# Attention on one core: TensorE's units regrouped from turns of one to turns of two

## The chip, the cores and the metric

The kernel runs on one core of a Trainium2 chip. The metric is the device time of one execution in microseconds (us), median of several runs. The profile is of one further execution.

## The reference

Input: x of 4 sequences x 1024 positions x 128 channels. Three stages follow one another:

```python
x1  = layernorm(x + ssm(x))   # diagonal state-space mixer
a   = x1 + attn(x1)           # layernorm, causal depthwise conv of 3, qkv, rope, 16 heads of
                              # 8 channels, causal softmax over 1024 keys, projection
f   = a + moe(a)              # layernorm, argmax router, 4 experts, silu(gate) * value
out = layernorm(x1 + f)       # everything in float32
```

The change is in the attention: for each sequence and head, scores = q k^T / sqrt(8), a causal mask, softmax over the keys, and the product with the values.

## The kernel before, in words

**Groups.** The attention works on 16 groups `n` (4 sequences x 4 groups of 4 heads). Each group passes through three kinds of TensorE work.

- *Maxima*: 40 units, in 20 pairs (`MAXU`, `max_pair`, line 769, masks line 779). Unit = one block of 128 queries against up to 512 keys, for one head or two. Each unit fills one PSUM bank, and VectorE (DVE) reduces it to the row maximum (`reduce_unit`, line 1364). A pair holds an even and an odd head, which lie in the two halves of the array's rows. Units on the diagonal end with a mask product for both banks of the pair, and only then is the pair announced to DVE. The banks are 5, 6 and 7, used in rotation by the list `RING`; `take_bank` makes TensorE wait until the user three places earlier in `RING` has been read. Three other users have a place in `RING`: `MAXIMA` (the turning of the group's row maxima, `turn_max`), `OUT_0` and `OUT_1` (the turning of the two halves of a finished group's output, `turn_out`, line 637, which DVE then normalises at lines 1378 and 1381). `RING` has 43 users and is filled up with two empty places to 45.
- *Exponentials*: 20 units (`EXPU`, `exp_unit`, line 794, masks line 801), transposed scores of up to 512 queries for 2 or 4 heads, in two banks; two such pairs of banks (0 to 3) alternate. ScalarE (ACT) takes the exponential into `pT` (line 1126). The row maximum enters as additional rows of the product, which SyncE's queue writes into `qs` from `m_neg` (line 543) after ACT negated it (`negate_max`, line 1093).
- *Value products*: `weigh`, line 821, 8 matmuls of 128 rows and 32 columns of the array, into bank 4. Exponential units of two heads are weighed in twos (the first call of the two returns at once), units of four heads one by one. ACT copies each finished half (`copy_out`, line 1100).

**Rounds.** `step(n, ...)` is one round of TensorE: the maxima of group `n`, beside the last `TAILU` exponential units of group n-2 and then the first `HEAD` of group n-1 (`HEAD = 13`, `TAILU = 7`). The round has 20 turns `k`; each issues one exponential unit, one maxima pair, a turning if one is due (`turn_max` at k = 1, `turn_out` at k = 5 and 12), and the value products of the unit two turns back. In the trace's terms a round's sequence is: exponential (E), maxima pair (M), E, M, value products (W), E, M, E, M, W, and so on, with a W after each turn where units of four heads are weighed.

Rounds 1 to 3 are written out, rounds 4 to 15 run in a hardware loop of three passes with four rounds each, and rounds 16 and 17 hold what is left of the last two groups, without maxima. In these two, and behind them, TensorE also does the following work of the layer (`beside`: projection, router), interleaved by hand through the tables `AT_O` to `AT_R`. ACT and DVE run the same steps in their own order, with waits on semaphores. Every engine executes its own instructions in the order written.

Of the kernel before, what the change touches and what calls it, by code (L numbers as in the profile page):

```python
# [31 lines left out]
NB = 4  # L32
# [140 lines left out]
def layer_kernel(nc, const, x, log_a, b_w, c_w, d_vec, ln1_w, ln1_b, ln2_w, ln2_b, conv_w,  # L173
                 attn_w, proj_w, router_w, expert_wv, expert_proj, out):
    ctx = ExitStack()
    with ctx:
# [126 lines left out]
        tail = rc("tail", [P, NE], U32)  # L303
# [144 lines left out]
        HALF0 = sum(1 for e in EXPU if e[0] == 0)  # L448


        HEAD = 13
        TAILU = NEU - HEAD
        LAST = NEU + TAILU

# [2 lines left out]

        MAXIMA, OUT_0, OUT_1 = "maxima", "out 0", "out 1"
        RING = []
        for k in range(NEU):  # L460
            RING += [2 * k, 2 * k + 1] + {1: [MAXIMA], 5: [OUT_0], 12: [OUT_1]}.get(k, [])
        RING += [None] * (-len(RING) % 3)
        assert len(RING) % 3 == 0

        AFTER_0, AFTER_1 = RING[RING.index(OUT_0) + 1], RING[RING.index(OUT_1) + 1]

        def ring_bank(what):
            return 5 + RING.index(what) % 3
# [164 lines left out]
        def _(pe):  # L633
# [203 lines left out]
            def beside(at):  # L837

                for b in range(NB):
                    if at == AT_O[b]:  # L840
                        turn_o(b)
                    if at == AT_P[b]:
                        project(b)
                    if at == AT_Z[b]:
                        turn_normal(b)
                    if at == AT_L[b]:
                        logits(b)
                    if at == AT_R[b]:
                        count_before(b)
# [47 lines left out]
            def step(n, mb, g, maxima=True, tail=True, head=True, at=None):  # L897


                lo, lo_g = n - 2, (g + 2) % 4  # L900
                hi, hi_g = n - 1, (g + 3) % 4
                for k in range(TAILU + (HEAD if head else 0)):
                    if k < TAILU and tail:
                        exp_unit(lo, lo_g, HEAD + k)
                    if k >= TAILU:
                        exp_unit(hi, hi_g, k - TAILU)
                    if maxima:
                        max_pair(n, mb, g, k)
                    if at is not None:
                        beside(at + k)  # L910
                    if k == 1 and head:

                        if maxima:
                            take_bank(n, MAXIMA)
                        else:
                            pe.wait_ge(s_on, 2 * (n - 2))
                        turn_max(hi, (g + 1) % 2, ring_bank(MAXIMA) if maxima else 5)
                    if k == 5 and tail:
                        if maxima:
                            take_bank(n, OUT_0)  # L920
                        elif head:
                            pe.wait_ge(s_mn, n)
                        else:
                            pe.wait_ge(s_on, 2 * lo)
                        turn_out(lo, 0, ring_bank(OUT_0) if maxima else 5)
                    if k == 12 and tail:
                        if maxima:
                            take_bank(n, OUT_1)
                        else:
                            pe.wait_ge(s_on, 2 * lo + 1)  # L930
                        turn_out(lo, 1, ring_bank(OUT_1) if maxima else 5)

                    if k - 2 < TAILU:
                        if tail:
                            weigh(lo, lo_g % 2, HEAD + k - 2)
                    else:
                        weigh(hi, hi_g % 2, k - 2 - TAILU)

            for k in range(NMU // 2):
                max_pair(0, 0, 0, k)  # L940
# [87 lines left out]
        def _(act):  # L1028
# [100 lines left out]
            def step(n, tail=True, head=True, at=None):  # L1129
                for k in range(TAILU + (HEAD if head else 0)):  # L1130
                    if k < TAILU and tail:
                        exp_unit(n - 2, HEAD + k)
                    if k >= TAILU:
                        exp_unit(n - 1, k - TAILU)
                    if at is not None:
                        beside(at + k)
                    if k == 2 and head:
                        negate_max(n - 1, not tail, ring_bank(MAXIMA) if at is None else 5)
                    if k == TAILU + 1 and tail:
                        copy_out(n - 2, 1)  # L1140
                    if k == TAILU + HALF0 + 1:
                        copy_out(n - 1, 0)
# [70 lines left out]
        def _(dve):  # L1213
# [262 lines left out]
                V.tensor_copy(dest[:, b, :], rank[:, :]).then_inc(s_dest, 1)  # L1476

            for at in range(AT_END):
                if at in (5, 12, NEU + 5, LAST):
                    n = 4 * NB - 2 if at < NEU else 4 * NB - 1  # L1480
                    normalise(n, NB - 1, n % 4, 0 if at % NEU == 5 else 1)
                for b in range(NB):
                    if at == AT_P[b]:
                        add_and_normalise(b)
                    if at == AT_L[b]:
                        pick_experts(b)
                    if at == AT_R[b]:
                        choose_rows(b)
                if at == AT_R[2]:

                    chain.link(V.memset(zrow[:, :, :], 0.0))
                    V.tensor_copy(zrow[:, :, D:DI].bitcast(U32), con(C_IDZ, 2 * NE).unsqueeze(2)
                                  ).then_inc(s_zrow, 1)
# [205 lines left out]
```

## Time and profile before

| | us |
|---|---|
| median of 3 runs | 994.25 (992.12 to 996.21) |
| the profiled execution | 998.35 |
| its span, first to last instruction | 996.5 |
| matmuls busy | 801.5 (80% of the span) |
| DVE busy | 607.9 (61%) |
| ACT busy | 432.7 (43%) |
| 320 exponentials, line 1126 | 290.6 |
| maxima matmuls, line 769 | 214.4 |
| value products, line 821 | 169.7 |
| exponential matmuls, line 794 | 156.4 |

Instructions of one engine overlap in part, so a busy time is a union. The end of a matmul is modelled; a start is observed. The attention fills the time from about 176 to about 792 us.

### The profile page before, as it was taken

What the parts mean: (1) busy time and instruction counts of PE and PEld (TensorE: products, weight loads), DVE (VectorE), ACT (ScalarE), POOL (GpSimd) and SP (SyncE); (2) the same over time, 40 slices, a digit from 0 to 9 for tenths busy, and PEclk for the clock granted to TensorE, in tenths of its full rate; (3) what the DMA queues carried; (4) which work ended last, traced back from release to release, by engine and by line L of the source; (5) the groups of instructions that cost most, each with busy time, mean ns of one, the idle gap of its engine ahead of it and who ended that gap; (6) DMA issues with size and microseconds to landing.
All of it is one profiled execution on the core that took longest, in us unless ns stands there. A gap on an engine that the chain in (4) does not pass through costs nothing.

```text
span 996.5 us, 18711 instructions
## 1 busy us (share of the span) xinstructions
PE 801.5 (80%) x6121; PEld 447.6 (45%) x6122; DVE 607.9 (61%) x1347; ACT 432.7 (43%) x575; POOL 140.7 (14%) x133
## 2 busy tenths in 40 slices
PE   1767966789999999989999988999888762999950
PEld 1643833344444444444444434444454461666640
DVE  4567576777777777757777757777633343333327
ACT  2010035025555555545555546655655320555533
POOL 5112213100000000000000000000004426233232
PEclk9877977559999999989999989999977755999985
DMA  3013105420552022112202201200000001111123
GB/s 126 1 43 109 59 0 170 127 44 2 108 100 43 15 45 47 31 18 46 37 12 45 46 19 30 46 3 3 2 2 22 22 21 54 37 41 42 41 88 101
DMA packets 26302, 46.06 MB, mean 46 GB/s; under 512 B 5664, under 2 KB 19024, under 8 KB 24176
## 3 DMA queue, kind: packets, MB, share of 16 engines
q1 hardware_dynamic: 23792, 39.48, 17.5%
q0 software_dynamic: 2176, 4.48, 1.4%
q10 hardware_dynamic: 256, 1.05, 0.4%
q8 instruction: 50, 0.82, 0.4%
q14 instruction: 28, 0.23, 0.1%
HBM read 28.59 MB, written 15.49 MB: 44 GB/s over the span
## 4 chain that ended last, share of the span: by engine, by line
PE 65%; DVE 14%; issue 10%; ACT 4%; POOL 2%; DMA 2%; ACTq 1%; SPq 1%; DVEq 0%; POOLq 0%
PE ps L821 15%; PE ps L769 12%; PE ps L794 9%; PE ps L980 6%; PE ps L637 5%; PE ps L779 5%; DVE mx L1364 4%; DVE mxb L1364 4%; PE ps L998 3%; PE ps L801 3%; PE ps L711 2%; POOL h_sorted L1643 1%; PE ps L871 1%; DVE hc L1322 1%; DVE zz L1424 1%
## 5 line engine op out<-in xcount | busy, mean ns | idle before, releaser
L1126 ACT ACTIVATE pT<-ps 128x1024 f32<-128x1024 f32 (+1 forms) x320 | 290.6, 938 | 257.5 <-PE ps L801 176.9
L1364 DVE TENSOR_REDUCE mx<-ps 128x1 f32<-128x512 f32 (+2 forms) x448 | 272.1, 647 | 111.0 <-PE ps L779 74.6
L769 PE MATMUL ps<-ks,qs 64*128 64x512 f32 (+3 forms) x768 | 214.4, 424 | 44.4 <-DVE mxb L1364 18.3
L821 PE MATMUL ps<-pT,vs 128*32 128x512 f32 (+3 forms) x1536 | 169.7, 516 | 0.0
L794 PE MATMUL ps<-qs,ks 64*128 64x512 f32 (+3 forms) x768 | 156.4, 426 | 6.1 <-issue 6.1
L769 PEld LDWEIGHTS ps<-ks,qs 64*128 64x128 f32 x768 | 102.8, 198 | 102.9 <-DVE mx L1364 51.5
L794 PEld LDWEIGHTS ps<-qs,ks 64*128 64x128 f32 x768 | 71.5, 191 | 137.2 <-issue 88.0
L1364 DVE TENSOR_REDUCE mxb<-ps 128x2 f32<-128x256 f32 (+2 forms) x192 | 106.7, 598 | 34.1 <-PE ps L779 29.9
L779 PE MATMUL ps<-mask_q,half_b 64*128 64x128 bf16 (+1 forms) x768 | 87.3, 253 | 0.0
L1619 POOL COPY vs<-v_all 128x288 f32 (+1 forms) x16 | 7.2, 456 | 507.3 <-PE ps L821 507.2
L980 PE MATMUL ps<-w_exp,hT_t 128*128 x144 | 69.5, 606 | 1.5 <-ACT hT_t L1163 1.5
L1522 DVE TENSOR_TENSOR act_v<-ps,gate 128x512 f32<-128x512 f32 x36 | 24.9, 692 | 69.8 <-PE ps L980 69.8
L801 PE MATMUL ps<-mask_k,half_b 64*128 64x128 bf16 (+1 forms) x768 | 64.9, 246 | 0.0
L711 PE MATMUL ps<-hc,w_qk 128*128 128x512 f32 x32 | 26.1, 962 | 27.2 <-DVE hc L1322 19.1
L821 PEld LDWEIGHTS ps<-pT,vs 128*32 128x32 f32 x1536 | 30.8, 109 | 38.1 <-issue 31.2
L1655 POOL DMA_INDIRECT y_rows<-y_row,y_id x36 | 34.5, 958 | 88.0 <-DVE y_row L1535 70.2
L1643 POOL DMA_INDIRECT h_sorted<-zz,dest x32 | 30.9, 966 | 100.0 <-DVE dest L1476 91.5
L779 PEld LDWEIGHTS ps<-mask_q,half_b 64*128 64x128 bf16 x768 | 33.7, 99 | 17.3 <-issue 10.3
L1170 ACT ACTIVATE gate<-ps 128x512 f32<-128x512 f32 x36 | 21.5, 597 | 42.4 <-PE ps L980 42.4
L998 PE MATMUL ps<-w_exp,act_T 128*128 x288 | 38.2, 276 | 0.8 <-DVE y_row L1535 0.7
L998 PEld LDWEIGHTS ps<-w_exp,act_T 128*128 128x128 f32 x288 | 35.0, 192 | 1.3 <-issue 1.3
L980 PEld LDWEIGHTS ps<-w_exp,hT_t 128*128 128x128 f32 x144 | 25.1, 195 | 20.3 <-issue 20.3
(189 smaller groups left out, 803.4 us busy)
## 6 DMA issues: line engine op xcount, KB each, us to landing
qs<-q_parts SPq DMA_DIRECT2D x60, 128.0 KB
ks<-k_parts SPq DMA_DIRECT2D x120, 64.0 KB
q_parts<-part SPq DMA_DIRECT2D x8, 512.0 KB
k_parts<-part SPq DMA_DIRECT2D x8, 512.0 KB
h_row<-h_sorted SPq DMA_DIRECT2D x36, 64.5 KB, 1.8
xt<-in_L_attn_x_dram SPq DMA_DIRECT2D x4, 512.0 KB, 4.7
w_exp<-in_L_ffn_expert_wv_dram SPq DMA_DIRECT2D x4, 512.0 KB, 9.3
yg<-y_rows SPq DMA_DIRECT2D x4, 512.0 KB, 4.1
```

Source lines behind the costliest of these rows:

```text
L637: return nc.tensor.transpose(out_, in_, ident[0:k, 0:k])
L711: last = mm(ps[:, 4 * u + at + h, :], w[:, k * D:(k + 1) * D], hc[u][:, 512 * h:512 * h + 512], start=True, stop=True)
L769: last = mm(ps[:, ring_bank(2 * k + r), a * nk:(a + 1) * nk], qs[g][rows(h, KZ), h // 2, t * P:(t + 1) * P], ks[g][rows(h, KZ), h // 2, k0 ...
L779: last = mm(o, half_b[rows(r, 64), c, :], mask_q[rows(r, 64), c, :].unsqueeze(1).broadcast_to([64, m, P]), start=False, stop=(c == 1), ski ...
L794: last = mm(ps[:, pair + bank, col:col + nq], ks[g][rows(h, KZ), h // 2, j * P:(j + 1) * P], qs[g][rows(h, KZ), h // 2, q0:q0 + nq], start ...
L801: last = mm(o, half_b[rows(r, 64), c, :], mask_k[rows(r, 64), c, :].unsqueeze(1).broadcast_to([64, m, P]), start=False, stop=(c == 1), ski ...
L821: last = mm(ps[VW * h:VW * h + VW, OBANK, q0 - 512 * half:512], vs[par][:, j, h, :], pT[u % 4][:, at:at + nq], start=(j == 0), stop=(j == ...
L980: mm(ps[:, 2 * s2 + v, :], hT_t[s2][:, :], w_exp[:, e, v * DFF:(v + 1) * DFF], start=True, stop=True).then_inc(s_gv, 1)
L998: last = mm(ps[:, YBANK, 0:D], act_T[s2][:, f, :], w_exp[:, e, at:at + D], start=(f == 0), stop=(f == FT - 1))
L1126: A(pT[k % 4][:, 0:w].rearrange("p (r q) -> p r q", r=2), ps[:, pair:pair + 2, 0:w // 2], ACT.Exp, scale=SCALE).then_inc(s_ex, 1)
L1364: V.tensor_reduce(to[:, heads[0] % 2, at:at + m, col], ps[:, ring_bank(idx), 0:m * nk].rearrange("p (h k) -> p h k", h=m), AX_X, ALU.max). ...
L1643: G_.indirect_dma_start(out=h_sorted, out_offset=bass.IndirectOffsetOnAxis(ap=dest[:, b, r:r + 1], axis=0), in_=zz[b % 2][:, r, :], in_off ...
```

## The change

A round becomes ten turns `i` of two units each: maxima pair 2i, exponential units 2i and 2i+1, maxima pair 2i+1, any turning that is due, and the value products of units 2i-2 and 2i-1. So the order M E E M W takes the place of E M E M W. `HEAD` becomes 12, so that both parts of a round are even. The turnings move: `turn_max` behind maxima pair 3 (it was behind pair 1), `turn_out` behind pairs 5 and 15 (they were behind 5 and 12); `RING` follows, with the same 43 users and two empty places. DVE normalises right after the unit ahead of the turning in `RING` instead of after the unit behind it. The numbers of instructions stay as they were.

```diff
-        HEAD = 13
+        HEAD = 12
         TAILU = NEU - HEAD
 ...
         RING = []
-        for k in range(NEU):
-            RING += [2 * k, 2 * k + 1] + {1: [MAXIMA], 5: [OUT_0], 12: [OUT_1]}.get(k, [])
+        TURNS = NEU // 2
+        AT_MAX, AT_OUT0, AT_OUT1 = 1, 2, 7
+        for i in range(TURNS):
+            RING += [4 * i, 4 * i + 1, 4 * i + 2, 4 * i + 3]
+            RING += {AT_MAX: [MAXIMA], AT_OUT0: [OUT_0], AT_OUT1: [OUT_1]}.get(i, [])
         RING += [None] * (-len(RING) % 3)
 ...
-        AFTER_0, AFTER_1 = RING[RING.index(OUT_0) + 1], RING[RING.index(OUT_1) + 1]
+        AFTER_0, AFTER_1 = RING[RING.index(OUT_0) - 1], RING[RING.index(OUT_1) - 1]
 ...
-                for k in range(TAILU + (HEAD if head else 0)):
-                    if k < TAILU and tail:
-                        exp_unit(lo, lo_g, HEAD + k)
-                    if k >= TAILU:
-                        exp_unit(hi, hi_g, k - TAILU)
+                for i in range(TURNS if head else TAILU // 2):
                     if maxima:
-                        max_pair(n, mb, g, k)
+                        max_pair(n, mb, g, 2 * i)
+                    for k in (2 * i, 2 * i + 1):
+                        if k < TAILU and tail:
+                            exp_unit(lo, lo_g, HEAD + k)
+                        if k >= TAILU:
+                            exp_unit(hi, hi_g, k - TAILU)
+                    if maxima:
+                        max_pair(n, mb, g, 2 * i + 1)
                     if at is not None:
-                        beside(at + k)
-                    if k == 1 and head:
+                        beside(at + 2 * i)
+                        beside(at + 2 * i + 1)
+                    if i == AT_MAX and head:
 ...
-                    if k == 5 and tail:
+                    if i == AT_OUT0 and tail:
 ...
-                    if k == 12 and tail:
+                    if i == AT_OUT1 and tail:
 ...
-                    if k - 2 < TAILU:
-                        if tail:
-                            weigh(lo, lo_g % 2, HEAD + k - 2)
-                    else:
-                        weigh(hi, hi_g % 2, k - 2 - TAILU)
+                    for k in (2 * i - 2, 2 * i - 1):
+                        if k < TAILU:
+                            if tail:
+                                weigh(lo, lo_g % 2, HEAD + k)
+                        else:
+                            weigh(hi, hi_g % 2, k - TAILU)
 ...
-                    if k == 2 and head:
+                    if k == 2 * AT_MAX + 1 and head:
                         negate_max(n - 1, not tail, ring_bank(MAXIMA) if at is None else 5)
 ...
-                if at in (5, 12, NEU + 5, LAST):
+                if at in (2 * AT_OUT0 + 2, 2 * AT_OUT1 + 2, NEU + 2 * AT_OUT0 + 2, LAST):
                     n = 4 * NB - 2 if at < NEU else 4 * NB - 1
-                    normalise(n, NB - 1, n % 4, 0 if at % NEU == 5 else 1)
+                    normalise(n, NB - 1, n % 4, 0 if at % NEU == 2 * AT_OUT0 + 2 else 1)
```

## Rows read from the trace of the kernel before

**Rows 1.** The page's part 4, the chain that ended last: shares by engine.

```profile
PE 65%; DVE 14%; issue 10%; ACT 4%; POOL 2%; DMA 2%; ACTq 1%; SPq 1%; DVEq 0%; POOLq 0%
```

**Rows 2.** The waits, 240 to 717 us: total us, times, longest us.

```profile
PEld ps L769 <- DVE mx L1364: 33.2, 81, 0.8
...
PEld ps L769 <- DVE mxb L1364: 27.7, 38, 1.4
...
PEld ps L769 <- DVE o_all L1381: 9.5, 14, 0.7
```

**Rows 3.** Timeline of DVE: start us, duration; three rounds' last step (combining the maxima).

```profile
545.42 0.17 DVE L1369 TENSOR_TENSOR mx<-mx,mxb 128x16 f32<-128x16 f32 x1
...
579.05 0.18 DVE L1369 TENSOR_TENSOR mx<-mx,mxb 128x16 f32<-128x16 f32 x1
...
616.94 0.18 DVE L1369 TENSOR_TENSOR mx<-mx,mxb 128x16 f32<-128x16 f32 x1
```

**Rows 4.** Timeline, one turn of two units: start us, us, engine, line, what, idle before.

```profile
540.14 0.50 PE L794 MATMUL ps<-qs,ks 64*128 64x512 f32 x2
...
540.48 0.39 PE L769 MATMUL ps<-ks,qs 64*128 64x512 f32 x2
...
540.71 0.39 PE L794 MATMUL ps<-qs,ks 64*128 64x512 f32 x2
...
540.91 1.29 DVE L1364 TENSOR_REDUCE mx<-ps 128x1 f32<-128x512 f32 x2 [0.59 <-PE ps L769]
540.94 0.39 PE L769 MATMUL ps<-ks,qs 64*128 64x512 f32 x1
...
541.65 0.50 PE L769 MATMUL ps<-ks,qs 64*128 64x512 f32 x1 [0.32 <-DVE mx L1364]
...
542.21 1.07 PE L821 MATMUL ps<-pT,vs 128*32 128x512 f32 x8
...
543.21 0.50 PE L794 MATMUL ps<-qs,ks 64*128 64x512 f32 x2
```

**Rows 5.** Timeline, where one round goes over into the next.

```profile
543.87 0.48 PE L794 MATMUL ps<-qs,ks 64*128 64x512 f32 x2
544.10 1.29 DVE L1364 TENSOR_REDUCE mxb<-ps 128x1 f32<-128x512 f32 x2 [0.54 <-PE ps L779]
...
545.44 0.52 PE L769 MATMUL ps<-ks,qs 64*128 64x128 f32 x4 [1.09 <-DVE mxb L1364]
```

**Rows 6.** Windows: length, busy PE, PEld, DVE, ACT, POOL; then PEclk, DMA, GB/s.

```profile
511.76:545.42 33.66, 31.04 (x297) 14.82 (x297) 24.83 (x47) 19.17 (x24) 0.45 (x1) 1.00 0.20 35
...
580.00:585.00 5.00, 4.22 (x26) 1.84 (x26) 0.76 (x2) 1.02 (x1) 0.00 (x0) 0.50 0.02 7
```

**Rows 7.** Timeline of TensorE: a turning, value products of 384 columns, a masked pair.

```profile
532.82 0.65 PE L637 MATMUL ps<-cst,oT 128*128 128x128 f32 x4 [0.18 <-DVE mxb L1364]
...
533.40 0.85 PE L821 MATMUL ps<-pT,vs 128*32 128x384 f32 x8
...
534.19 0.50 PE L794 MATMUL ps<-qs,ks 64*128 64x512 f32 x2
...
551.52 0.42 PE L769 MATMUL ps<-ks,qs 64*128 64x384 f32 x2
...
551.88 0.42 PE L794 MATMUL ps<-qs,ks 64*128 64x384 f32 x2
```

**Rows 8.** Timeline of DVE: a normalisation and the reduction behind it.

```profile
535.56 0.24 DVE L1378 RECIPROCAL rden<-ps 128x16 f32<-128x16 f32 x1
...
536.16 0.68 DVE L1364 TENSOR_REDUCE mx<-ps 128x1 f32<-128x512 f32 x1
```

**Rows 9.** Timeline: issue of the negated maxima.

```profile
550.29 1.30 SPq L543 DMA_DIRECT2D qs<-m_neg  x2
```

**Rows 10.** Timeline: the first product that reads them.

```profile
557.95 0.50 PE L794 MATMUL ps<-qs,ks 64*128 64x512 f32 x2
```

**Rows 11.** DMA issues: count, KB each, median us to landing.

```profile
h_row<-h_sorted SPq DMA_DIRECT2D x36, 64.5 KB, 1.8
```

## The prediction

> **What bounds the kernel now.** I read the chain that ended last first: TensorE holds 65% of it, VectorE (DVE) 14% [rows 1]. So TensorE's sequence sets the time and DVE interrupts it. Where it does so is in the list of waits. In the 477 us of attention rounds, weight loads of the maxima (L769) stood 33.2 + 27.7 + 9.5 = 70.4 us in 133 waits, all for DVE to empty a bank [rows 2]. The timeline gives the beat: DVE's last step of a round comes at 545.42, 579.05 and 616.94, so a plain round takes 33.63 us, and one with the hardware loop's jump 37.89 [rows 3]. Within a plain round DVE is busy 24.83 of 33.66 us and ACT 19.17 [rows 6]: neither is full, yet TensorE waits. The reason is the spacing.
>
> **How a wait arises.** Take two units of before [rows 4]. Exponential product E at 540.14, maxima pair M at 540.48, E at 540.71, M again at 540.94: the two pairs begin 0.46 us apart. DVE starts on the first pair at 540.91, 0.43 after it began, and needs 1.29 / 2 = 0.645 per bank. With three banks, the second bank of the second pair is the first bank of the first, free at 541.555; its matmul starts at 541.65, that is 0.10 later. Unhindered it would have run beside its partner at 540.94. The mask products and the value products W (542.21) come behind it, and the next E at 543.21. Before the following pair, W and E leave DVE a gap of over a microsecond, in which TensorE asks nothing of it. So the gaps between pairs alternate, short (E) and long (W + E), around a need of 1.29 us per pair. At the seam of rounds there is a second wait: E at 543.87, and M, which could follow 0.34 later, starts at 545.44, because the 45 places of the ring put the round's first unit on the bank of the last one, whose reduction ends at 544.10 + 1.29 = 545.39 [rows 5]. That costs 1.23 us.
>
> **What the change does to a turn.** The order M E E M W makes the gaps two E and one W. I lay one plain turn with the rows' spacings: E or M 0.23, the first matmul after W 0.34 [rows 4]. M at 0, E at 0.34 and 0.57, M at 0.80. DVE starts at 0.11 + 0.43 = 0.54 and frees the first bank at 1.19, so the second bank of the second M starts at 1.29 instead of 0.80. W follows 0.42 later (estimate: 0.23 and some 0.2 for the change of shape) at 1.71, and ends at 2.70. DVE ends its four reductions at 3.12, but the next M at 2.70 already finds its banks free (the third reduction ends at 2.48). The turn takes 2.70 us, against 3.07 for two units in [rows 4], whose second pair had masks.
>
> **The whole round.** The terms of TensorE's work: W 1.00 for 512 columns and 0.79 for 384 [rows 4, 7], hence 0.57 and 0.36 for 256 and 128 (estimate, linear in columns); a turning of the output 0.58; a masked pair of 384 columns 0.36 [rows 7], hence 0.41 to 0.47 for masked units of other shapes (estimate by columns). By these the ten turns need, without a wait, 2.62, 3.15, 3.40, 2.41, 2.54, 2.71, 2.41, 2.81, 2.18 and 2.56: together 26.8 us. The old order needs 27.4, since its four-head units are weighed singly: 12 blocks of W instead of 10, each with 0.2 before and 0.11 behind it. So the old round contains 33.65 - 27.4 = 6.3 us of waits (the 1.23 of the seam and ten smaller ones).
>
> Then I laid the ten turns with DVE's reductions (0.645; 0.51 for 384 columns; 0.60 for a normalisation [rows 8]) and the ring's rule. They start at 0, 2.74, 5.90, 9.56, 12.05, 14.60, 17.49, 19.98, 23.15 and 25.85, and W ends at 28.83. The waits left are 0.26 in the third turn (second bank of pair 5, then the turning), 0.36 in the eighth (the same), 0.52 and 0.42 in the last two, about 0.4 over the others. The seam remains: pair 0 follows the last W at once and needs the last reduction, which ends at 29.18, so the round ends at 29.28. The seam costs 0.45 instead of 1.23, as W now covers most of it. Gain per plain round: 33.63 - 29.28 = 4.35 us. DVE would be busy 24.83 / 29.28 = 85%.
>
> **Edits with no cost, and their cover.** ACT needs 1.02 + 0.92 for two exponentials of a turn of at least 2.4 us: covered. The product E 2i waits for the exponential of 2i - 2, one turn old; in my layout it is at least 0.5 us early, also where ACT copies an output half in between. W stays one turn behind, so the four `pT` buffers suffice. The turning of the maxima moves from pair 1 to pair 3, and ACT's negation with it; behind it SyncE's queue issues two DMAs in 1.30 us [rows 9], and the stage loads behind these wait for a group's last exponential, more than a round ahead of their use. The first E that reads the maxima starts at 557.95 before, 6.4 us after the issue ended at 551.59 [rows 9, 10]; it now comes at 12.6 in my layout, against an issue that ends near 7.5: 5 us are left. The landing itself is not shown; the nearest row, a larger load on the same queue, takes 1.8 [rows 11].
>
> **What costs.** (1) The two rounds with a jump: 37.89 - 33.63 = 4.26 more than a plain one. The jump's idle time also covered the 1.23 of the seam; now it covers 0.45, so I take 0.8 more. Behind it TensorE's granted clock stands at 0.50, its 1.2 GHz level, in the 5 us shown [rows 6], as before; 0.1 for that. These rounds gain 4.35 - 0.9 = 3.45. (2) `HEAD` 12 moves one exponential unit behind the maxima: an E and half a W, about 0.9, in the last round; and round 1 starts its exponentials one pair later, at most a pair's 1.29. I take 1 + 1. (3) Rounds 16 and 17: two E now stand ahead of other work that waits for transposes and DVE, and W behind it. Bounds from +4 (one W of 1.00 pushed behind each of four blocks) to -4 (ACT finds one exponential more in each); I take 0, having no row nearer to either end.
>
> **Sum.** Of the 14 rounds with both maxima and exponentials of two groups, 12 plain x 4.35 = 52.2, two x 3.45 = 6.9, less 2: 57 us. Against the profiled execution's 998.35 that is 941; this execution lies 4.1 above the median of the runs shown, so against 994.25 it is 937.
>
> **The Trainium skill against this.** The 133 waits of [rows 2] repeat in every round. The Trainium skill, "Perfetto Trace Analysis", section Optimization Strategy, says that a gap which keeps recurring on the engine that should be full can mean too few buffers in PSUM for the next tile; and "TensorEngine Tiling (Array Packing)", section Key Properties, that a change of tiling mode drains the array. By the first the change, which adds no bank, leaves the waits; by the second only the two saved blocks of W count. The sum would then be the second rival below, 988, instead of 937. The wait in [rows 4] speaks against the first rule here: it follows a pair that came only 0.46 us behind its predecessor, while DVE is idle elsewhere.
>
> **Rivals.**
> *Half the gain.* Each bank that passes from DVE back to TensorE costs 0.10 and from TensorE to DVE 0.43 to 0.6; with DVE at 85% small delays could add up, since a late reduction now also holds back two E behind an M that stands first. If half of the 3.8 us saved on waits is lost again, a round gains 2.4: 14 x 2.4 - 2 = 32, so 962. For it: DVE's share; against it: M finds its banks free in 8 of 10 turn starts by 0.1 us or more.
> *The waits stay.* The banks are three as before, and DVE's delay per bank is the same; the short gap is merely moved. Only 2 x 0.31 per round are saved, 8.7 less 2: 988. This also is the case in which the change doesn't do what it says.
> *More than forecast.* If the waits inside the turns vanish too, the round falls to 27.2: 14 x 6.4 - 4 = 86, so 908. It is bounded by DVE's 24.83 and the seam.
> *Slower.* The negated maxima land too late for the first E of a group. The turn 5 us after the issue decides: a landing below 5 us costs nothing, each microsecond beyond it 15 us in all. To end over 0.5% above 994 it must take about 9.2 us (57 + 5 over 15 is 4.2 late). At 10 us it gives 937 + 75 = 1012. For it: nothing in the trace waits there now, so the landing isn't seen; against it: 1.8 in [rows 11].
>
> **How the numbers follow.** Forecast, with 40 to 72 us gained (922 to 954): 0.63. Half the gain: 0.14. More: 0.09. Waits stay: 0.08. Slower: 0.06. A difference of 0.5%, about 5 us, is what a measurement here tells from none; of "the waits stay" a third would fall within it. So faster 0.91, same 0.03, slower 0.06. The range leaves out both outer ends: 914 to 968, which holds the forecast, most of half the gain and a part of more.
>
> **What would show it.** Right: rounds (combining steps on L1369) 29 to 30 us apart; DVE at 85% in them; L769's waits for DVE down to about a third; the seam's wait below 0.6; E pairs 0.23 apart, each exponential pair of ACT running together. Wrong: E (L794) waiting for `m_neg`'s DMA or for ACT at turn 5; rounds at 31 or more with DVE waits at M first after W; a longer stretch between the last combining step and the end of attention, which would be the rounds without maxima.

## The result and the profile after

The changed kernel takes 932.83 us (median of 4 runs, 929.58 to 935.35) against 993.69 for the kernel before beside it (992.12 to 996.21): a ratio of 0.936, 95% interval 0.932 to 0.939. The forecast was 937, with a range of 914 to 968. The profiled execution took 933.82 us, its span 932.0. Of the kernel with split blocks in experiment 4 the profiled execution was slow (896.37 us, the other three 882.71 to 887.95), so its time is left out, and of its trace only plain rounds are used, in which every turn but three, told of there, lasts as long as in the kernel it is compared with, to 0.02 us.

The chain that ended last in the changed kernel, shares by engine (for [rows 1]):

```profile
PE 67%; DVE 12%; issue 9%; ACT 4%; POOL 2%; ACTq 2%; DMA 2%; SPq 1%; DVEq 0%; POOLq 0%
```

Timeline of DVE in the changed kernel, the last step of each round (for [rows 3]; L1369 is now L1377):

```profile
207.72 0.18 DVE L1377 TENSOR_TENSOR mx<-mx,mxb 128x16 f32<-128x16 f32 x1
...
448.27 0.17 DVE L1377 TENSOR_TENSOR mx<-mx,mxb 128x16 f32<-128x16 f32 x1
477.25 0.17 DVE L1377 TENSOR_TENSOR mx<-mx,mxb 128x16 f32<-128x16 f32 x1
...
535.21 0.17 DVE L1377 TENSOR_TENSOR mx<-mx,mxb 128x16 f32<-128x16 f32 x1
570.17 0.17 DVE L1377 TENSOR_TENSOR mx<-mx,mxb 128x16 f32<-128x16 f32 x1
...
657.11 0.17 DVE L1377 TENSOR_TENSOR mx<-mx,mxb 128x16 f32<-128x16 f32 x1
```

A plain round is 28.98 us long where it was 33.63; the one with the loop's jump, 535.21 to 570.17, takes 34.96 where it was 37.89. By these steps the two spans, 996.5 and 932.0, part as follows (the same steps of before stand at 205.84, 237.72 and 717.87):

| stretch | before | after | difference |
|---|---|---|---|
| up to the first combining step | 205.84 | 207.72 | +1.88 |
| round 1 | 31.88 | 32.34 | +0.46 |
| the next 14 rounds | 480.15 | 417.05 | -63.10 |
| behind the last combining step | 278.63 | 274.89 | -3.74 |
| span | 996.5 | 932.0 | -64.5 |

The first line is work that the change does not touch; in the traces of the nine kernels here with full reductions it lasts from 201.67 to 207.72 us, so such a difference of some microseconds says nothing about the change.

One turn of the changed kernel in its timeline (for [rows 4]); weight loads are left out:

```profile
471.19 0.50 PE L772 MATMUL ps<-ks,qs 64*128 64x512 f32 x2
...
471.52 0.63 PE L797 MATMUL ps<-qs,ks 64*128 64x512 f32 x4
471.72 2.48 DVE L1372 TENSOR_REDUCE mx<-ps 128x1 f32<-128x512 f32 x4 [0.26 <-PE ps L772]
471.96 1.94 ACT L1134 ACTIVATE pT<-ps 128x1024 f32<-128x1024 f32 x2
471.99 0.98 PE L772 MATMUL ps<-ks,qs 64*128 64x512 f32 x2
472.90 1.06 PE L824 MATMUL ps<-pT,vs 128*32 128x512 f32 x8
473.89 0.50 PE L772 MATMUL ps<-ks,qs 64*128 64x512 f32 x2
```

M at 471.19 finds its banks free, two exponential products stand under one line of four, the second M begins 0.80 behind the first and its line lasts 0.98, because its second bank is still being reduced. W follows at 472.90 and the next M at 473.89: 2.70 us, the figure that the prediction's layout gave. Four reductions run without a pause (2.48), and so do the two exponentials (1.94).

Where one round goes over into the next (for [rows 5]):

```profile
475.86 1.06 PE L824 MATMUL ps<-pT,vs 128*32 128x512 f32 x8
...
477.27 0.52 PE L772 MATMUL ps<-ks,qs 64*128 64x128 f32 x4 [0.34 <-DVE mxb L1372]
```

The seam's wait is 0.34, where [rows 5] show 1.09.

The waits for DVE in the changed kernel, 240 to 660 us (total us, times, longest us; for [rows 2]), and behind them the rows of the kernel before, 240 to 717 us, in which the matmuls themselves (PE) waited:

```profile
PEld ps L772 <- DVE mx L1372: 78.9, 113, 1.7
...
PEld ps L772 <- DVE mxb L1372: 35.5, 52, 1.2
...
PE ps L772 <- DVE mxb L1372: 4.2, 12, 0.4
...
PE ps L772 <- DVE mx L1372: 1.4, 2, 1.2
```

```profile
PE ps L769 <- DVE mxb L1364: 14.4, 25, 1.2
...
PE ps L769 <- DVE mx L1364: 9.2, 41, 0.3
...
PE ps L769 <- DVE o_all L1381: 5.1, 14, 0.4
```

Read alone, the weight loads' rows would say that the waits grew. They count the idle time of the weight loader, which now often passes while a block of W runs: M stands directly behind W. The matmuls' own rows, 4.2 + 1.4 = 5.6 us in 420 us, are what TensorE stood still for a maxima bank where nothing ran; in the kernel before they held 14.4 + 9.2 + 5.1 = 28.7 us in 477. The rest of a wait hides in a matmul line that lasts longer (0.98 above).

Windows of one plain round of the changed kernel (columns as in [rows 6]):

```profile
448.27:477.25 28.98, 28.52 (x297) 14.99 (x297) 24.77 (x48) 18.77 (x23) 0.45 (x1) 1.00 0.23 40
```

DVE has the work it had (24.77 us) in a shorter round: 85%. For the same reason as above, PE's 28.52 is not all work.

### The profile page after: what moved, and what is told of

It reads as the page before. It is cut to its first block, busy times and chain, and to the rows that moved or that the text cites. A ratio compares the mean times of both kernels' runs of the same rounds, so it can differ in the third digit from the quotient of the medians.

```text
span 932.0 us, 18707 instructions
## 1 busy us (share of the span) xinstructions
PE 763.8 (82%) x6121; PEld 449.9 (48%) x6122; DVE 610.0 (65%) x1347; ACT 426.8 (46%) x575; POOL 140.7 (15%) x133
## 4 chain that ended last, share of the span: by engine, by line
PE 67%; DVE 12%; issue 9%; ACT 4%; POOL 2%; ACTq 2%; DMA 2%; SPq 1%; DVEq 0%; POOLq 0%
PE ps L772 14%; PE ps L824 13%; PE ps L797 7%; PE ps L988 7%; PE ps L640 6%; PE ps L782 5%; DVE mx L1372 5%; PE ps L1006 4%; PE ps L804 3%; PE ps L714 2%; DVE mxb L1372 2%; POOL h_sorted L1651 2%; PE ps L874 1%; ACTq L498 1%; DVE hc L1330 1%
## 5 line engine op out<-in xcount | busy, mean ns | idle before, releaser
L1134 ACT ACTIVATE pT<-ps 128x1024 f32<-128x1024 f32 (+1 forms) x320 | 283.4, 939 | 188.1 <-PE ps L804 129.3
L1372 DVE TENSOR_REDUCE mx<-ps 128x1 f32<-128x512 f32 (+2 forms) x448 | 266.1, 647 | 70.5 <-PE ps L782 47.1
L772 PE MATMUL ps<-ks,qs 64*128 64x512 f32 (+3 forms) x768 | 210.0, 447 | 28.3 <-issue 11.5
L824 PE MATMUL ps<-pT,vs 128*32 128x512 f32 (+3 forms) x1536 | 163.3, 514 | 0.1
L797 PE MATMUL ps<-qs,ks 64*128 64x512 f32 (+3 forms) x768 | 131.4, 396 | 4.3 <-ACT pT L1134 4.3
L782 PE MATMUL ps<-mask_q,half_b 64*128 64x128 bf16 (+1 forms) x768 | 90.1, 255 | 0.0
L824 PEld LDWEIGHTS ps<-pT,vs 128*32 128x32 f32 x1536 | 33.9, 110 | 38.3 <-issue 25.6
L714 PE MATMUL ps<-hc,w_qk 128*128 128x512 f32 x32 | 24.1, 896 | 27.2 <-DVE hc L1330 19.1
L782 PEld LDWEIGHTS ps<-mask_q,half_b 64*128 64x128 bf16 x768 | 35.7, 100 | 17.5 <-issue 10.6
## 6 DMA issues: line engine op xcount, KB each, us to landing
h_row<-h_sorted SPq DMA_DIRECT2D x36, 64.5 KB, 1.8
```

Source lines behind the costliest of these rows:

```text
L714: last = mm(ps[:, 4 * u + at + h, :], w[:, k * D:(k + 1) * D], hc[u][:, 512 * h:512 * h + 512], start=True, stop=True)
L772: last = mm(ps[:, ring_bank(2 * k + r), a * nk:(a + 1) * nk], qs[g][rows(h, KZ), h // 2, t * P:(t + 1) * P], ks[g][rows(h, KZ), h // 2, k0 ...
L782: last = mm(o, half_b[rows(r, 64), c, :], mask_q[rows(r, 64), c, :].unsqueeze(1).broadcast_to([64, m, P]), start=False, stop=(c == 1), ski ...
L797: last = mm(ps[:, pair + bank, col:col + nq], ks[g][rows(h, KZ), h // 2, j * P:(j + 1) * P], qs[g][rows(h, KZ), h // 2, q0:q0 + nq], start ...
L824: last = mm(ps[VW * h:VW * h + VW, OBANK, q0 - 512 * half:512], vs[par][:, j, h, :], pT[u % 4][:, at:at + nq], start=(j == 0), stop=(j == ...
L1134: A(pT[k % 4][:, 0:w].rearrange("p (r q) -> p r q", r=2), ps[:, pair:pair + 2, 0:w // 2], ACT.Exp, scale=SCALE).then_inc(s_ex, 1)
```

## The experiments

In the names below, E M E M W and the like are the order of one turn of two units; "short reductions" means that each reduction of the maxima reads only the first quarter of its columns, with the scale divided by 16. It leaves three quarters of the scores out of the maxima, and shows what the order on TensorE costs when DVE is nearly out of the way.

**1. The order alone.** The changed kernel, all its other edits kept, with three other orders.

```diff
                 for i in range(TURNS if head else TAILU // 2):
-                    if maxima:
-                        max_pair(n, mb, g, 2 * i)
                     for k in (2 * i, 2 * i + 1):
...
-                    if maxima:
-                        max_pair(n, mb, g, 2 * i + 1)
+                        if maxima:
+                            max_pair(n, mb, g, k)
```

This is E M E M W; with `max_pair` in a loop of its own behind the exponentials it is E E M M W, and with it ahead of each `exp_unit` M E M E W.

> The changed kernel with the old order inside its turns of two units: E M E M W instead of M E E M W; HEAD 12, ring, turnings and the blocks of value products as after the change. If the spacing of the maxima pairs makes the gain, the second bank of the second pair waits again (pairs 0.46 us apart), a plain turn takes 2.93 instead of 2.70 us, the round 32 to 33.3, the whole 975 to 990 us. If fewer and longer blocks (turns of two, two blocks of value products less) make it, the round stays at 29.0 and the whole at about 933.

> The changed kernel with E E M M W in its turns: the fewest changes between kinds of work, the two maxima pairs next to each other. Spacing: the second pair comes 0.23 us behind the first, its second bank waits for a reduction that ends about 1.1 after the first pair began, so some 0.5 to 0.9 us per turn are lost; round 33 to 35.5, whole 990 to 1025 us, no better than before the change. Blocks: 933 or a little less.

> The changed kernel with M E M E W in its turns: a pair still stands first behind the value products, but only one E lies between the pairs. Spacing: the second pair's second bank is free at the same moment as in M E E M W (1.29 us into a plain turn), but one E (0.23 to 0.47) now comes after that wait instead of inside it: 0.2 to 0.4 per turn lost, round 31 to 33, whole 960 to 985 us. If what counts is that a pair stands first (the seam covered by the value products), 933 to 940.

Measured: E M E M W 971.38 us (ratio 0.975, 0.968 to 0.982), rounds of 32.1; E E M M W 1023.88 (1.027, 1.020 to 1.034), rounds of 35.2; M E M E W 970.93 (0.975, 0.969 to 0.982), rounds of 31.83. The first ended 4 us below its band of time, with the round inside its band; the other two lie where the spacing put them. E E M M W has the fewest changes between kinds of work and is the slowest, so the number of such changes does not make the difference. The timeline of E M E M W: two combining steps of DVE, one round apart, and the same turn as the one shown above:

```profile
496.84 0.18 DVE L1375 TENSOR_TENSOR mx<-mx,mxb 128x16 f32<-128x16 f32 x1
...
528.94 0.18 DVE L1375 TENSOR_TENSOR mx<-mx,mxb 128x16 f32<-128x16 f32 x1
```

```profile
522.42 0.50 PE L797 MATMUL ps<-qs,ks 64*128 64x512 f32 x2
522.75 0.40 PE L772 MATMUL ps<-ks,qs 64*128 64x512 f32 x2
522.99 0.39 PE L797 MATMUL ps<-qs,ks 64*128 64x512 f32 x2
523.22 0.39 PE L772 MATMUL ps<-ks,qs 64*128 64x512 f32 x1
523.93 0.50 PE L772 MATMUL ps<-ks,qs 64*128 64x512 f32 x1 [0.32 <-DVE mx L1370]
524.36 1.07 PE L824 MATMUL ps<-pT,vs 128*32 128x512 f32 x8
525.36 0.50 PE L797 MATMUL ps<-qs,ks 64*128 64x512 f32 x2
```

The pairs are 0.47 apart again, the second bank of the second pair starts 0.71 after the first (523.93 - 523.22), and the turn takes 2.94 instead of 2.70. In E E M M W the pairs have no E between them, and the matmul stands still for 0.55:

```profile
527.30 0.62 PE L772 MATMUL ps<-ks,qs 64*128 64x512 f32 x3
...
528.47 0.49 PE L772 MATMUL ps<-ks,qs 64*128 64x512 f32 x1 [0.55 <-DVE mx L1371]
```

The work on every engine is the same in all four kernels, and so are the three banks. The spacing of the pairs alone moves the round from 28.98 over 31.83 and 32.1 to 35.2. Of the 4.65 us that a round gained, E M E M W against the changed kernel gives 3.1 to the order.

**2. `HEAD` 12 alone, in the kernel before.**

```diff
-        HEAD = 13
+        HEAD = 12
```

> The kernel before with HEAD = 12 and nothing else: turns of one unit, E M E M W, turnings at k = 1, 5 and 12. It parts HEAD from the rest. The changed kernel with E M E M W had rounds of 32.1 us; splitting two blocks of value products cost 0.99 and moving two turnings off the value products 0.26 us per round. If these make the difference to the old turns, the round is 33.1 to 33.6 and the whole, with some 3 us less behind the last round, 985 to 993 us. If HEAD itself made part of the gain (other units beside the masked pairs), the round is below 33. The stretch behind the last combining step: 275 to 277 us if HEAD makes it shorter, 278 to 281 if not.

Measured: 982.54 us (0.984, 0.978 to 0.991), rounds of 32.80. That is 0.84 per round, more than the 0 to 0.5 of the first case. The timeline at its seam shows where:

```profile
531.40 1.07 PE L821 MATMUL ps<-pT,vs 128*32 128x512 f32 x8
532.40 0.50 PE L794 MATMUL ps<-qs,ks 64*128 64x512 f32 x2
532.81 0.52 PE L769 MATMUL ps<-ks,qs 64*128 64x128 f32 x4
```

In the kernel before, the seam had E alone between the last maxima and the next round's first [rows 5]; here a block of W comes first, and the next round's M follows E at 0.41. So the seam was relieved by `HEAD`, whatever the order inside the turn. (Other waits, of 0.97 at an output's bank and 0.50 at that of the negated maxima, take part of the 1.09 back.) Behind the last combining step this kernel has 278.16 us, not 275 to 277: that part of the expectation failed. Yet its attention ends earlier: the activation that follows it on the chain starts 69.69 us behind the last combining step, against 74.78 before and 71.54 in the changed kernel, and the first product of the experts (line 980, in the changed kernel 988) runs 122.39 us behind it, against 125.26 and 121.43. Most of the 2.87 us is lost right there. The windows (columns as in [rows 6]) that begin 4 us behind that product, in the kernel before (843.13) and in this one (824.03):

```profile
847.00:851.00 4.00, 3.50 (x12) 1.80 (x13) 1.09 (x4) 1.79 (x4) 0.00 (x0) 1.00 0.08 21
```

```profile
828.00:832.00 4.00, 3.36 (x5) 1.41 (x5) 0.59 (x2) 1.06 (x2) 0.00 (x0) 0.50 0.07 17
```

In both, TensorE had waited some 18 us for a transfer before (18.02 and 18.28), and its granted clock stood at 0.50, the 1.2 GHz level, when the experts began. In these 4 us it is back at 1.00, the 2.4 GHz level, in the one trace and still at 0.50 in the other, and 12 matmuls run instead of 5. From the first product to the 17th (the fifth group of four) it took 15.79 us instead of 13.30. So `HEAD` 12 does shorten the stretch, and a clock that came back later hid it here. (Of the 5.1 us at the activation 2.2 are lost before the experts begin, most of it up to GpSimd's part of the sorting; why is not shown.)

E M E M W with groups of two (32.1) stands 0.7 below this kernel's 32.80. So the three parts follow one another: `HEAD` 0.84, turns of two with two blocks of W fewer 0.7, the order 3.1. They are the steps of this sequence of kernels; in another sequence they could be parted otherwise.

**3. DVE nearly out of the way.** Before, the changed kernel and E M E M W, each with short reductions.

```diff
-SCALE = float(1.0 / np.sqrt(np.float32(HD)))
+SCALE = float(1.0 / np.sqrt(np.float32(HD))) / 16
...
-                V.tensor_reduce(to[:, heads[0] % 2, at:at + m, col], ps[:, ring_bank(idx), 0:m * nk].rearrange("p (h k) -> p h k", h=m),
+                V.tensor_reduce(to[:, heads[0] % 2, at:at + m, col], ps[:, ring_bank(idx), 0:m * nk].rearrange("p (h k) -> p h k", h=m)[:, :, 0:nk // 4],
```

> The kernel before, with each maxima reduction reading only the first quarter of its columns (the row maximum is then that of a part of the keys; the softmax scale is also divided by 16 so that no exponential overflows). DVE's reduction of a full bank falls from 0.645 to some 0.25 us (estimate). If DVE's emptying of the banks is what the old order waits for, most of the 6.3 us of waits per round go: round 28 to 29.5, whole 915 to 935 us. If the old order is slow for another reason (changes between kinds of work), the round stays above 32 and the whole above 970.

> The changed kernel with the same short reductions and scale. Spacing: with cheap reductions the order matters little; the round falls to 27 to 27.8 (work without waits 26.8), whole 903 to 916 us, and the distance to the kernel before with the same reductions shrinks from 61 to 10 to 30 us. If the change's gain does not come from DVE's banks, that distance stays near 61.

> The changed kernel with short reductions (they read the first quarter of each head's columns; the scale is divided by 16) and the order E M E M W in its turns of two units; the grouping of the value products, the turnings and HEAD 12 stay. It stands beside the changed kernel with short reductions (872.88, round 26.21) and the kernel before with them (917.9, round 29.12). If the order costs only because of the wait for full reductions, the round is 26.2 to 26.6 and the time 873 to 880; what the two short kernels differ in beyond the blocks of W (0.99) and the turnings (0.26) then comes from units handled one at a time and HEAD 13. If the spacing of 0.46 us still loses to the rest of a bank's round trip (0.43 + 0.10 + the short reduction), the round is 27.4 to 28 and the time 889 to 900.

Measured: before 917.90 us with rounds of 29.12, changed 872.88 with 26.21, E M E M W 907.06 with 28.41. Three expectations were missed: the first two lie 45 us apart, not 10 to 30; the changed kernel, 872.88, is below its 903 to 916, and its round below the 26.8 that I had counted as its work; and E M E M W is slower than either of its cases. Windows of one round of the changed kernel with short reductions:

```profile
401.85:428.06 26.21, 26.21 (x302) 14.24 (x299) 10.90 (x47) 18.78 (x24) 0.46 (x1) 1.00 0.26 44
```

DVE is busy 10.90 of 26.21 us and TensorE shows no gap (a wait can still hide in a matmul line that lasts longer, so its work is at most this). In E M E M W, at the same DVE work, a turn without masks looks like this; behind it stand the two maxima pairs of the same turn in the changed kernel with short reductions:

```profile
418.45 0.40 PE L772 MATMUL ps<-ks,qs 64*128 64x512 f32 x2
...
418.88 1.17 DVE L1370 TENSOR_REDUCE mx<-ps 128x1 f32<-128x128 f32 x4 [0.76 <-PE ps L772]
418.92 0.80 PE L772 MATMUL ps<-ks,qs 64*128 64x512 f32 x2
419.23 0.18 PEld L772 LDWEIGHTS ps<-ks,qs 64*128 64x128 f32 x1 [0.35 <-DVE mx L1370]
```

```profile
403.42 0.50 PE L772 MATMUL ps<-ks,qs 64*128 64x512 f32 x2
...
404.22 0.58 PE L772 MATMUL ps<-ks,qs 64*128 64x512 f32 x2
```

The second pair's line lasts 0.80 in the one order and 0.58 in the other. DVE is idle for 0.76 and starts 0.43 after the first pair began; the pair's first bank comes back to TensorE at 419.23, when the second bank of the second pair loads its weights. That trip of a bank takes 0.78 (419.23 - 418.45). The old order asks for the bank again after 0.47, the new one after 0.80, so one waits 0.31 and the other almost nothing. It is not DVE's throughput but the bank's whole trip that the spacing must cover. The ten turns of E M E M W are each 0.13 to 0.26 longer, so 2.2 us per round (28.41 - 26.21) remain of the order's 3.1 when the reductions take a quarter of their columns.

**4. What blocks and turnings cost.** In the changed kernel with short reductions, either the two output turnings were put ahead of the second maxima pair (away from W), or the first four-head unit of two turns was weighed by itself, which makes 12 blocks of W from 10.

```diff
+                    if i == AT_OUT0 and tail and maxima:
+                        if maxima:
+                            take_bank(n, OUT_0)
...
+                        turn_out(lo, 0, ring_bank(OUT_0) if maxima else 5)
...
                     if maxima:
                         max_pair(n, mb, g, 2 * i + 1)
```

```diff
                         max_pair(n, mb, g, 2 * i)
+                    alone = maxima and 2 * i - 2 in (6, TAILU + 4)
+                    if alone and i == 4 and tail:
+                        weigh(lo, lo_g % 2, HEAD + 6)
+                    if alone and i == 7:
+                        weigh(hi, hi_g % 2, 4)
```

> The changed kernel with short reductions (a quarter of the columns, softmax scale divided by 16), and the two turnings of the output half a turn earlier, between the exponential units and the second maxima pair, so that they no longer stand right ahead of the value products. With short reductions the round of the changed kernel is 26.21 us and nearly without waits. If a turning shares the change of shape with the value products when it stands next to them, each of the two now pays its own: round 26.6 to 26.9, whole 878 to 883 us. If only the count of blocks of value products matters, 26.2 and 873.

> The changed kernel with short reductions and scale as before, but the value products of the first four-head unit of each two issued alone behind the first maxima pair: 12 blocks of value products in a round instead of 10. By the prediction's 0.31 us per block the round goes from 26.21 to 26.8 and the whole from 873 to about 882. If a block's change of shape costs nothing, 26.2 and 873; if it is what remains between the two orders with short reductions (2.9 us per round), 28 and more, above 898.

Measured: turnings away from W 881.44 us, rounds of 26.47, so 0.13 per turning, below the first case's 26.6 to 26.9. That the time lies in that case's band is luck: 0.26 in each of 14 rounds is 3.6 us, and the stretch up to the first combining step, which the edit does not touch, was 200.93 in this trace and 194.34 in that of the changed kernel with short reductions.

Blocks split: 885.54 us (three executions), rounds of 27.20, so 0.99 more, and above the 26.8 of the first case. Not all of it is the price of a block. Laid beside the round of the changed kernel with short reductions (by the starts of the matmuls), the two turns with a split block are 0.34 and 0.20 longer, and the turn behind the first of them 0.43. There E waits for ACT. The two exponential units of that turn in the kernel without the split, and behind them with it:

```profile
422.23 0.34 PE L797 MATMUL ps<-qs,ks 64*128 64x384 f32 x2
...
422.51 0.44 PE L797 MATMUL ps<-qs,ks 64*128 64x384 f32 x2
```

```profile
350.30 0.43 PE L797 MATMUL ps<-qs,ks 64*128 64x384 f32 x2
...
351.01 0.44 PE L797 MATMUL ps<-qs,ks 64*128 64x384 f32 x2 [0.15 <-ACT pT L1141]
```

They follow each other at 0.28 without the split and at 0.71 with it: the split block pushed the exponential products of its own turn back, ACT finished them later, and the bank pair that the second unit needs was not free. So a block costs 0.27 on average, near the prediction's 0.31, and the other 0.43 is a wait that only this placement of the block has.

**5. The rounds without maxima.** The changed kernel with rounds 16 and 17 as before, one unit at a time; then with their turnings at the old places too.

```diff
+                if not maxima:
+                    for k in range(TAILU + (HEAD if head else 0)):
+                        if k < TAILU:
+                            exp_unit(lo, lo_g, HEAD + k)
+                        else:
+                            exp_unit(hi, hi_g, k - TAILU)
+                        beside(at + k)
...
+                    return
```

> The changed kernel, but the two rounds without maxima (16 and 17) issue one exponential unit per turn again, with the other work and the value products between. The profile after the change has 274.9 us from the last combining step to the end, before 278.6. If the two exponentials ahead of the waits make this, the stretch goes back to 277 to 280 and the whole to 935 to 938; if it is chance or comes from elsewhere, 933 and the stretch at about 275.

> The changed kernel with one unit per turn in rounds 16 and 17 and the output's turnings there back at k = 5 and 12 (DVE's normalisations too). The stretch behind the last combining step is 278.6 us before the change, 274.9 after it, and 274.8 with one unit per turn alone. If the place of the turnings made the difference, the stretch returns to 277.5 to 280 us; if the length of these rounds (HEAD 12) or the start made it, it stays at 274 to 276.

Measured: 931.16 us (0.936, 0.930 to 0.943) and 931.93 (0.936, 0.932 to 0.940), rounds of 28.97, and 274.8 and 275.7 behind the last combining step against 274.89. So neither two exponential units ahead of other work nor the turnings' place made those 3.74 us. That the ends agree so closely is partly chance: the first expert product comes 119.37 and 120.15 us behind that step, earlier than the 121.43 of the changed kernel, and the late return of the clock seen in experiment 2 (15.66 and 15.77 us up to the 17th product, against 13.33) takes it back.

**6. The divisions off DVE.** In the changed kernel ACT copies each half output out of its bank and GpSimd divides it, in rounds 2 to 15.

```diff
-                    if idx == AFTER_0 and tail:
-                        normalise(n - 2, b, (g + 2) % 4, 0, ring_bank(OUT_0))
...
+            def take_out(lo, half):
+                act.wait_ge(s_ot, 2 * lo + half + 1 + OT_CREDIT)
...
+                A(o_tmp[half][:, :, :, :], o[:, :, :, 0:VC], ACT.Copy).then_inc(s_of, 1)
...
+                G_.tensor_tensor(rden[half][:, :, :], o_tmp[half][:, :, :, HD], minus[:, :, :], ALU.pow).then_inc(s_rd, 1)
```

> The changed kernel, with the division of the output halves taken off DVE in rounds 2 to 15: ACT copies the turned half out of its bank behind the exponentials of turns 2 and 7, GpSimd divides (a power of -1 and a product). DVE loses two normalisations of 0.6 us per round. If DVE's reductions are now what TensorE waits for (2.8 us per round against short reductions), the round falls from 28.97 to 28.0 to 28.6 and the whole to 915 to 928 us. If ACT frees the turning's bank later than DVE did, or GpSimd is late, the round stays at 29 or rises, 932 to 945.

Measured: 928.54 us (0.930, 0.924 to 0.936), which the interval does not part from the changed kernel (0.932 to 0.939). The windows of one round:

```profile
444.96:473.94 28.98, 28.54 (x297) 14.95 (x297) 23.85 (x44) 19.26 (x25) 7.08 (x5) 1.00 0.22 40
```

DVE lost 0.92 us of work and the round none of its 28.98. The expected 28.0 to 28.6 failed. The reason is where the division stood: DVE's first reduction behind it, in the changed kernel and in this one.

```profile
457.73 0.29 DVE L1389 TENSOR_TENSOR o_all<-ps,rden 128x128 f32 x1
458.23 2.49 DVE L1372 TENSOR_REDUCE mx<-ps 128x1 f32<-128x512 f32 x4 [0.21 <-PE ps L772]
```

```profile
454.93 2.49 DVE L1385 TENSOR_REDUCE mx<-ps 128x1 f32<-128x512 f32 x4 [0.81 <-PE ps L776]
```

Both start 0.54 after their maxima pair (457.69 and 454.39), and DVE is merely idle for 0.81 instead of 0.21 before. ACT did not free the bank later either: it had read it 1.06 us after the turning began (452.81 to 453.87), DVE after 1.91 (456.11 to 458.02). So this much of DVE's work stood in a pause, and the total of DVE's work does not set the round.

## Why the prediction was right, step by step

**Spacing, and the turn laid from it: right.** The laid starts of the turns were 2.74, 5.90, 9.56, 12.05, 14.60, 17.49, 19.98, 23.15 and 25.85 into the round, which was to end at 29.28. In the trace, from M at 448.29, they are 2.84, 5.81, 9.40, 11.89, 14.35, 17.28, 19.77, 22.90, 25.60 and 28.98. Experiments 1 and 3 show the cause: with the same work, banks and blocks the order alone costs 3.1 us per round, and 2.2 still with DVE busy for 42% of it. The step on which all rests is met to a hundredth: the second bank of the second pair was to start 0.49 behind the first, and starts 0.48 behind it (471.99 and 472.47, the two matmuls under one line above). The trace also shows DVE at 85%, the seam's wait at 0.34 and the pairs of ACT together, as listed beforehand; the round of 28.98 lies just below the 29 to 30 that were listed. The weight loads' rows did not fall to a third, for the reason told above. I should have named the matmuls' own rows, which fell from 28.7 to 5.6 us.

**The terms of the gain per round.**

| term | predicted | runs |
|---|---|---|
| TensorE's work in a new round | 26.8 | at most 26.21 (short reductions) |
| waits left in it | 2.5 | 2.77 (28.98 - 26.21) |
| work saved by two blocks fewer | 2 x 0.31 | 0.54 (0.34 + 0.20) |
| turnings beside W instead of alone | 0 | 0.26 (estimate: two at 0.13) |
| gain of a plain round | 4.35 | 4.65 |

The turnings had no term. In the kernel before, the first output turning and that of the maxima stood alone (an E follows each), the second output turning already stood beside W [rows 7]; the 0.13 is measured on output turnings and taken for that of the maxima too. With these terms the old round's work is 26.21 + 0.54 + 0.26 = 27.0, where 27.4 were counted, and its waits are 6.6, where 6.3 were; the new round has 0.6 less work than counted and 0.3 more waits. So the order saved 33.63 - 27.0 - 2.77 = 3.9 us of waits where 3.8 were predicted. The steps of the experiments add up to the same: 3.1 for the order and 0.84 for `HEAD` are waits, 0.7 is about the work saved (0.8). But the prediction had put the seam down to the new order and priced `HEAD` as a loss; experiment 2 shows that `HEAD` 12 alone gains 0.84, mostly at the seam.

**Costs.** The jump rounds gained 7.8 us together against 6.9: the jump now costs 5.1 and 6.0 us over a plain round, where it cost 5.3 and 4.3. Round 1 lost 0.46 against 1. The step that failed is the other half of (2), one unit more in the last round: instead of +1 the stretch behind the last combining step is 3.74 shorter. `HEAD` 12 shortens it, as far as two kernels with 13 can show. In the twelve kernels with 12 the first expert product runs 119.37 to 123.40 us behind that step, in the two with 13 at 125.26 and 127.33. Behind it, six of the twelve, `HEAD` 12 alone among them, lose some 2.4 us to the clock's later return. Why an added unit shortens the stretch, and why the clock returns later in some traces, is not settled.

**Sum and rivals.** 12 plain rounds gave 55.3 (52.2 predicted), with jumps 63.1; in all 64.5 of span against 57, of which 4.7 are the term just named. By the medians the gain is 60.9, since the profiled execution of before lay further above its median than that of after. The 4.7 came in by luck: they are no part of the mechanism that was forecast. "The waits stay" is out: the waits went with the banks unchanged. "Half the gain" is out at 4.65 per round. "More" asked for 27.2 per round: that floor was not too low (26.21 with short reductions), but the second pair of each turn still waits. "Slower" did not come near deciding: the negated maxima are issued by 455.57, 7.3 into the round, the first E that reads them runs at 460.61, 12.3 into it, and it waits for nothing.

**Two rules of the Trainium skill.** The Trainium skill, "Perfetto Trace Analysis", section Optimization Strategy, reads a recurring gap as a possible shortage of buffers. Here the waits shrank from 6.6 to 2.8 us per round with the same three banks, so here it was not too few banks but the order in which they were asked for. The Trainium skill, "TensorEngine Tiling (Array Packing)", section Key Properties, says that switching the tiling mode drains TensorE. Experiment 4 agrees with it, without showing a drain as such: each block that is not joined to another costs 0.20 to 0.34 us. But by that rule alone the change would have gained the 0.54 us of two blocks per round, and it gained 4.65.

## What to carry to other kernels

When a ring of banks links a producer and a consumer that is not full, lay the requests in time and compare each gap with the trip of one bank (here 0.43 from product to reduction, the reduction, 0.10 back): filling the short gaps with work that needs no bank gained 3.1 us of a round of 32.1 with no work removed. Join blocks that need another tiling of the array, and set single odd products beside them: here that was 0.2 to 0.34 us per block and 0.13 per turning. When an added piece makes a round longer, look turn by turn whether it is its own price or a wait that it starts elsewhere. Judge a wait by the matmuls' own idle rows and by matmul lines that grew longer, not by the weight loader's rows, which run beside other matmuls.

## What was unexpected of the hardware

With reductions cut to a quarter of their columns (DVE busy 42%, 10.90 of 26.21 us) the order still decided 2.2 us of 28.4 per round: a bank's trip of 0.78, most of it not the reduction, outlasts a spacing of 0.47. A turning of the output costs 0.13 us more when it does not stand next to W. And at the hardware loop's jump TensorE stood idle for 2.11 us before its first product, and the second maxima behind it waited 1.22 for DVE, which had itself been idle for 3.19 with nothing to wait for, a loss that the change made smaller (6.1 us of such idle time in two jumps before, 4.3 after) but left in place:

```profile
537.01 0.56 PE L772 MATMUL ps<-ks,qs 64*128 64x128 f32 x4 [2.11 <-issue]
...
539.02 0.76 DVE L1372 TENSOR_REDUCE mx<-ps 128x2 f32<-128x256 f32 x2 [3.19 <-issue]
539.50 0.79 PE L772 MATMUL ps<-ks,qs 64*128 64x256 f32 x3 [1.22 <-DVE mx L1372]
```
